# Mixture-of-experts routing on one core: both gates and the first choice's rank travel in the scattered row

## The chip, the cores and the metric

One core of a Trainium2 chip runs the kernel; the metric is the device time of one execution in microseconds (us), the median of the runs. The engines are named as in the profile: PE (TensorE), DVE (VectorE), ACT (ScalarE), POOL (GpSimd) and SP (SyncE, which here only issues DMAs).

## What is computed

A graph attention layer over 8192 tokens, then a feed-forward layer with 8 experts of which each token uses 2. Only the second part is touched by the change:

```python
logits = jnp.einsum('bsd,de->bse', xn, Wr) + br
top_vals, top_idx = jax.lax.top_k(logits, K)          # K = 2
w = jax.nn.softmax(top_vals, axis=-1)
...
for e in range(E):                                     # E = 8
    h = jax.nn.gelu(jnp.einsum('bsd,dh->bsh', xn, W1[e]) + b1[e], approximate=False)
    y_e = jnp.einsum('bsh,hd->bsd', h, W2[e]) + b2[e]
    y = y + y_e * w_full[..., e, None]
return x + y
```

With two choices, the softmax of the two best logits is a sigmoid of their gap for the first choice and a sigmoid of minus the gap for the second. D is 256, the hidden width 512.

## The kernel before

Four stages run one after the other, each a block of five engine programs with a barrier between them: `project`, `attend` (some three quarters of the time), `route` and `experts`.

`route` reads the 8192 rows in 16 chunks `c` of 512 tokens (4 tiles of 128), and pairs the chunks into 8 groups `g` of 8 tiles. Per chunk, DVE takes mean and variance (`measure`, bn_stats at L1111 and bn_aggr at L1116), ACT the root (`root`, L1044), DVE normalises into `r_rows` (`normalise`, L1122 and L1125), PE turns the rows (`turn`, L1228), ACT copies them with gamma and beta (`turned`, L1055), PE multiplies with the router's weights (`scores`, L1238), ACT copies the scores (`scored`, L1066), PE turns them back (`by_token`, L1247) and ACT copies the logits (`read`, L1071). Per group, DVE picks the two best experts of each token (`choose`, 13 small operations, the last of them the gap at L1168), PE counts the places (`positions`, L1256 and L1260), and DVE works out the two slots (`locate`, L1175 to L1181). POOL then scatters: one indirect DMA for each tile and each choice, 128 rows each, 128 such DMAs in all (L1021). A row holds 256 values, the token's number, and at D + 1 the gate; the list of slots in memory has one region for each expert.

There is a single column for the gate. So ACT writes the first choice's gate (`first_gates`, L1078), POOL scatters the group for the first choice, ACT waits until these 8 DMAs have landed and overwrites the column with the second choice's gate (`second_gates`, L1082), and POOL scatters the group again. POOL's loop takes, at step g, the first choice of group g and then the second choice of group g - 1; the second choice of the last group comes after the loop. The order on each engine is written out by hand in the loops over `i` and `c`, and semaphores tie them together.

At the end DVE works out which expert owns each of the 39 tiles of 512 list rows (`r_table`) and SP stores it (L988); SP also blanks the tails of the regions (L985).

`experts` walks the 39 tiles `t`. SP loads 4 x 128 list rows (L1361) and the expert's weights. Each product is taken three times, with operands split in a high and a low part. PE turns the rows (L1529), makes the hidden layer in 4 pieces `m` (L1543) and the output (L1557). ACT copies and takes the Gelu; DVE makes the split parts (`split`, L1490 and L1492; `split_x`, L1483 and L1485) and adds the bias to the output (`with_bias`, L1500). ACT multiplies each row with its gate (`weigh`, L1437, the scale read from column D + 1), and POOL adds the rows to the output by indirect DMAs (L1400).

Of the kernel before, what the change touches and what calls it, by code (L numbers as in the profile page):

```python
# [856 lines left out]
def route(nc, x1_dram, slots, table, gamma, beta, wr, br, N, NS):  # L857
# [13 lines left out]
    with ExitStack() as ctx:  # L871
# [3 lines left out]
        def sem(name):  # L875
            return ctx.enter_context(nc.semaphore(name))
# [44 lines left out]
        table_i = sb("r_table", [P, 2, NS], U32)  # L921
# [31 lines left out]
        s_gate1 = sem("r_first_gates")  # L953
        s_gate2 = sem("r_second_gates")
# [4 lines left out]
        s_sc1 = [sem("r_first_scattered0"), sem("r_first_scattered1")]  # L959
        s_sc2 = sem("r_second_scattered")  # L960
# [11 lines left out]
        def _(sp):  # L972
# [14 lines left out]
            sp.wait_ge(s_table, 2)  # L987
# [5 lines left out]
        def _(pool):  # L993
# [25 lines left out]
            def scatter(g, k, landed):  # L1019
                for t in range(GT * g, GT * (g + 1)):  # L1020
                    nc.gpsimd.indirect_dma_start(out=slots,  # L1021
                                                 out_offset=bass.IndirectOffsetOnAxis(slot[:, k, t:t + 1], 0),
                                                 in_=rows[:, t, :], in_offset=None).then_inc(landed, 16)
# [12 lines left out]
            scatter(NG - 1, 1, s_sc2)  # L1036
            pool.wait_ge(s_sc2, 16 * NT)

        @block.scalar
        def _(act):  # L1040
# [33 lines left out]
            def first_gates(g):  # L1074
                act.wait_ge(s_gap, g + 1)
                if g == 0:
                    act.wait_ge(s_const, 14)
                nc.scalar.activation(rows[:, of(g), D + 1], gap[g % 3][:, :], ACT.Sigmoid).then_inc(s_gate1, 1)  # L1078

            def second_gates(g):  # L1080
                act.wait_ge(s_sc1[g % 2], 16 * GT * (g // 2 + 1))
                nc.scalar.activation(rows[:, of(g), D + 1], gap[g % 3][:, :], ACT.Sigmoid,  # L1082
                                     scale=-1.0).then_inc(s_gate2, 1)

            act.wait_ge(s_const, 1)
            for i in range(NC + 2):
                if i < NC:
                    root(i)
# [5 lines left out]
                if i >= 2 * GROUP + 1 and i % GROUP == 1:  # L1094
                    first_gates((i - 2 * GROUP - 1) // GROUP)
                if i >= 3 * GROUP + 1 and i % GROUP == 1:
                    second_gates((i - 3 * GROUP - 1) // GROUP)
            read(NC - 1)
            first_gates(NG - 1)
            for g in range(NG - 2, NG):  # L1100
                second_gates(g)

        @block.vector
        def _(dve):
# [48 lines left out]
            def choose(g):  # L1153
# [6 lines left out]
                pick(given, 0, one)  # L1160
                done(stt(out=rest[:, :, :], in0=one, scalar=-BIG, in1=given, op0=ALU.mult, op1=ALU.add))
# [4 lines left out]
                if g >= 3:  # L1166
                    dve.wait_ge(s_gate2, g - 2)
# [18 lines left out]
            for c in range(NC):  # L1186
                measure(c)
# [28 lines left out]
            ts(table_i[:, 0, :], found[:, 0, :], float(NE - 1), None, ALU.min).then_inc(s_table, 1)  # L1216
            tt(table_i[:, 1, :], found[:, 1, :], tiles[:, :], ALU.add).then_inc(s_table, 1)
# [67 lines left out]
def experts(nc, slots, table, NS, gamma, beta, w1, b1, w2, b2, out):  # L1285
# [7 lines left out]
    AHEAD = 2  # L1293
    with ExitStack() as ctx:
# [9 lines left out]
        owner = sb("e_owner", [1, 2 * NS], U32)  # L1304
        w1raw = sb("e_w1raw", [P, KD * HID])
# [21 lines left out]
        s_own = sem("e_table_loaded")  # L1327
# [302 lines left out]
```

## Time and profile before

| | us |
|---|---|
| median of 3 runs | 2936.68 |
| lowest and highest | 2933.69, 2940.88 |
| the profiled execution | 2941.23 |
| its span | 2939.5 |
| routing stage, from the span's start | about 2183 to 2420.8 |
| expert stage | about 2420.8 to 2939.5 |

Rows of a timeline give the start, the length, the engine, the line, the operation with the tiles it writes and reads, how many instructions are merged, and in brackets the idle time of the engine just before, with what ended it. Rows of a window give its length, the busy time and number of instructions of each engine, the clock that TensorE was granted (as a share of 2.4 GHz), the share of time in which the DMA engines were busy, and GB/s. Rows of a line give the shortest, median and longest duration in ns.

### The profile page before, as it was taken

To read this page: it belongs to the slowest core of one execution; us is meant where nothing else is said; L and a number is where in the kernel's file an instruction comes from. 1 tells how busy PE (TensorE), PEld (TensorE's weight loads), DVE (VectorE), ACT (ScalarE), POOL (GpSimd) and SP (SyncE) were. 2 spreads that over 40 slices of the span, in tenths; PEclk is the share of its full clock that TensorE was granted. 3 is DMA by queue.
4 is the path that set the end of the run, shared out by engine and by line. 5 is a ranking of instruction groups with operands and counts; after the bars stand their busy time and mean duration, and the time that the engine had idled before them with its cause. 6 is when DMAs were issued, how large, how long until landed. Compare 5 with 4: busy or idle time off the path is not lost. (4 is left out here: it accounts for less than half of the span.)

```text
span 2939.5 us, 101694 instructions
## 1 busy us (share of the span) xinstructions
PE 2630.0 (89%) x44926; PEld 2473.2 (84%) x44926; DVE 2504.3 (85%) x3205; ACT 2423.1 (82%) x3931; POOL 560.3 (19%) x458
## 2 busy tenths in 40 slices
PE   7869999999999999999999999999965509999997
PEld 3669999999999999999999999999952208888886
DVE  6989989999999999989999999999964417777775
ACT  6499999999999999999999999999943305566554
POOL 0000000000000000000000000000003663656565
PEclk9989999999999999999999999999986659999999
DMA  6858667675766667666575666662222347877863
GB/s 148 108 102 159 90 92 89 82 85 76 96 78 80 82 83 95 72 82 81 80 96 67 89 81 83 80 87 37 46 62 91 111 153 179 179 177 176 182 163 86
DMA packets 416092, 300.13 MB, mean 102 GB/s; under 512 B 306428, under 2 KB 376452, under 8 KB 407108
## 3 DMA queue, kind: packets, MB, share of 16 engines
q0 software_dynamic: 43200, 109.24, 31.6%
q1 hardware_dynamic: 372452, 184.39, 29.8%
q8 instruction: 354, 5.80, 0.8%
q14 instruction: 86, 0.70, 0.1%
HBM read 385.01 MB, written 129.30 MB: 175 GB/s over the span
## 5 line engine op out<-in xcount | busy, mean ns | idle before, releaser
L687 ACT ACTIVATE g_step<-src,dsharp 128x512 fp8e4<-128x512 f32 x3072 | 1895.2, 713 | 11.9 <-PE g_acc L844 10.4
L844 PE MATMUL g_acc<-V,g_B 128*128 128x130 f16 (+1 forms) x20480 | 1009.1, 210 | 65.9 <-DVE g_B L751 39.6
L844 PEld LDWEIGHTS g_acc<-V,g_B 128*128 128x128 fp8e4 x20480 | 973.4, 97 | 76.7 <-issue 76.3
L844 PE MATMUL g_acc<-V,g_step 128*128 128x130 f16 (+1 forms) x20480 | 1003.3, 209 | 20.7 <-issue 20.3
L844 PEld LDWEIGHTS g_acc<-V,g_step 128*128 128x128 fp8e4 x20480 | 969.8, 97 | 23.4 <-issue 23.1
L751 DVE TENSOR_TENSOR g_B<-g_step,g_A 128x2048 uint32<-128x2048 uint32 x256 | 584.3, 2283 | 17.0 <-ACT g_A L698 7.3
L757 DVE TENSOR_TENSOR g_step<-g_B,g_A 128x2048 uint32<-128x2048 uint32 x256 | 584.3, 2282 | 1.1
L730 DVE TENSOR_SCALAR g_step<-src,ndst 128x512 fp8e4<-128x512 f32 x1024 | 427.0, 478 | 30.5 <-PE g_acc L844 28.9
L59 POOL DMA_DIRECT2D adj_scratch<-in_adj x128 | 116.7, 913 | 1740.7 <-DVE g_B L751 1671.5
L1400 POOL DMA_INDIRECT out<-e_y,e_rows x156 | 294.3, 1886 | 218.6 <-ACT e_y L1437 162.9
L741 DVE TENSOR_SCALAR g_A<-raw 128x2048 fp8e4<-128x2048 fp8e5 x224 | 272.6, 1217 | 0.0
L1452 ACT ACTIVATE e_hid<-e_psH,e_b1c 128x512 f32<-128x512 f32 x156 | 106.4, 682 | 97.6 <-PE e_psH L1543 97.2
L1557 PE MATMUL e_psY<-e_w2h,e_hidh 128*128 128x256 f32 x624 | 175.0, 280 | 0.0
L1557 PE MATMUL e_psY<-e_w2h,e_hidl 128*128 128x256 f32 x624 | 174.9, 280 | 0.0
L1557 PE MATMUL e_psY<-e_w2l,e_hidh 128*128 128x256 f32 x624 | 174.3, 279 | 0.0
L1021 POOL DMA_INDIRECT slot_scratch<-r_rows,r_slot x128 | 124.3, 971 | 98.8 <-ACT r_rows L1078 61.7
L1543 PE MATMUL e_psH<-e_xTh,e_w1h 128*128 128x512 f32 x312 | 130.3, 418 | 10.4 <-issue 6.1
L1437 ACT ACTIVATE e_y<-e_y,e_rows 128x256 f32<-128x256 f32 x156 | 66.7, 499 | 77.1 <-DVE e_y L1500 77.1
L1543 PE MATMUL e_psH<-e_xTh,e_w1l 128*128 128x512 f32 x312 | 124.1, 398 | 0.0
L1543 PE MATMUL e_psH<-e_xTl,e_w1h 128*128 128x512 f32 x312 | 123.9, 397 | 0.0
L1557 PEld LDWEIGHTS e_psY<-e_w2h,e_hidh 128*128 128x128 f32 x624 | 117.1, 188 | 7.1
L1557 PEld LDWEIGHTS e_psY<-e_w2l,e_hidh 128*128 128x128 f32 x624 | 117.0, 188 | 7.1
(173 smaller groups left out, 1857.3 us busy)
## 6 DMA issues: line engine op xcount, KB each, us to landing
adj_scratch<-in_adj POOLq DMA_DIRECT2D x128, 512.0 KB, 8.8
e_rows<-slot_scratch SPq DMA_DIRECT2D x39, 516.0 KB, 4.1
e_w1raw<-in_L_ffn_W SPq DMA_DIRECT2D x39, 512.0 KB, 5.2
e_w2raw<-in_L_ffn_W SPq DMA_DIRECT2D x39, 512.0 KB, 4.4
src<-src_scratch SPq DMA_DIRECT2D x16, 1024.0 KB, 11.3
p_xin<-in_x SPq DMA_DIRECT2D x16, 512.0 KB, 3.4
out<-g_sums POOLq DMA_DIRECT2D x16, 512.0 KB, 11.6
r_xs<-out SPq DMA_DIRECT2D x16, 512.0 KB, 4.2
```

The source lines that it names most:

```text
L59: pool.dma_start(to[c, m // (CASTS // 2), p0:p0 + P // (CASTS // 2)], adj.rearrange("(k p q) j -> k p q j", q=2, p=P // (CASTS // 2))[k]). ...
L687: last = nc.scalar.activation(step[Q % SETS][:, h, jj, :], src[c % 2][:, h, :], ACT.Sigmoid, bias=dsharp[:, QT * q + jj, h:h + 1], scale=S ...
L730: last = nc.vector.tensor_scalar(step[Q % SETS][:, LAST, jj, :], src[c % 2][:, LAST, :], ndst[:, tile:tile + 1], None, ALU.is_gt, saturate ...
L741: nc.vector.tensor_scalar(to, bits, 0.0, None, ALU.is_gt, saturate=False).then_inc(s_Adve, 1)
L751: nc.vector.tensor_tensor(words(B[Q % PAIR]), words(step[Q % SETS]), many(Q), ALU.bitwise_and).then_inc(s_B, 1)
L757: nc.vector.tensor_tensor(words(step[Q % SETS]), words(B[Q % PAIR]), many(Q), ALU.bitwise_xor).then_inc(s_C, 1)
L844: last = nc.tensor.matmul(acc[:, bank, at:at + hi - lo], mask[:, h, jj, t * P:(t + 1) * P], rows[:, lo:hi], start=(q == 0 and jj == 0 and ...
L1021: nc.gpsimd.indirect_dma_start(out=slots, out_offset=bass.IndirectOffsetOnAxis(slot[:, k, t:t + 1], 0), in_=rows[:, t, :], in_offset=None) ...
L1400: nc.gpsimd.indirect_dma_start(out=out, out_offset=bass.IndirectOffsetOnAxis(rows[t % RING][:, j, D:D + 1].bitcast(U32), 0), in_=y[k][:, j ...
L1452: copy(hid[n % RING][:, :], psH[n % AHEAD][:, :], ACT.Gelu, bias=b1c[t % 2][:, m:m + 1]).then_inc(s_gelu, 1)
L1543: last = nc.tensor.matmul(psH[n % AHEAD][:, :], w[k][:, kd, m * P:(m + 1) * P], x[k][:, kd, :], start=(i == 0), stop=(i == len(products) - 1))
L1557: last = nc.tensor.matmul(psY[k][:, j, :], h[r][:, j * P:(j + 1) * P], w[k][:, m, :], start=(m == 0 and i == 0 and j % 2 == 0), stop=(m == ...
```

## The change

A list row grows from 258 to 260 columns. Column D + 1 now holds the rank of the first choice (8 minus the expert's number), D + 2 the first choice's gate and D + 3 the second's. ACT writes both gates in a row (`gates`), with no wait for a scatter in between, and POOL scatters each group first to its first and then to its second places. DVE writes the rank with one copy more in `choose`. The table gets a third row: for each of the 39 tiles the rank of the expert that owns it, which the expert stage loads into all partitions. There DVE picks the gate in three small operations (`gates`): (first - second) * (rank is mine) + second. Beside this, `measure` of both chunks of a pair, and the two roots, now stand together ahead of the pair, and the gates of a group stand at the start of ACT's step and not at its end.

```diff
-            for g in range(NG):
-                pool.wait_ge(s_nrm, GROUP * (g + 1))
-                pool.wait_ge(s_slot, 2 * g + 1)
-                pool.wait_ge(s_gate1, g + 1)
-                scatter(g, 0, s_sc1[g % 2])
-                if g:
-                    pool.wait_ge(s_slot, 2 * g)
-                    pool.wait_ge(s_gate2, g)
-                    scatter(g - 1, 1, s_sc2)
-            pool.wait_ge(s_slot, 2 * NG)
-            pool.wait_ge(s_gate2, NG)
-            scatter(NG - 1, 1, s_sc2)
-            pool.wait_ge(s_sc2, 16 * NT)
+            for g in range(NG):
+                pool.wait_ge(s_nrm, GROUP * (g + 1))
+                pool.wait_ge(s_gate, g + 1)
+                for k in range(2):
+                    pool.wait_ge(s_slot, 2 * g + k + 1)
+                    for t in range(GT * g, GT * (g + 1)):
+                        nc.gpsimd.indirect_dma_start(out=slots,
+                                                     out_offset=bass.IndirectOffsetOnAxis(slot[:, k, t:t + 1], 0),
+                                                     in_=rows[:, t, :], in_offset=None).then_inc(s_sc, 16)
+            pool.wait_ge(s_sc, 2 * 16 * NT)
...
-            def second_gates(g):
-                act.wait_ge(s_sc1[g % 2], 16 * GT * (g // 2 + 1))
-                nc.scalar.activation(rows[:, of(g), D + 1], gap[g % 3][:, :], ACT.Sigmoid,
-                                     scale=-1.0).then_inc(s_gate2, 1)
+                nc.scalar.activation(rows[:, of(g), D + 2], gap[g % 3][:, :], ACT.Sigmoid)
+                nc.scalar.activation(rows[:, of(g), D + 3], gap[g % 3][:, :], ACT.Sigmoid,
+                                     scale=-1.0).then_inc(s_gate, 1)
 
             act.wait_ge(s_const, 1)
             for i in range(NC + 2):
-                if i < NC:
-                    root(i)
+                if i >= 2 * GROUP + 1 and i % GROUP == 1:
+                    gates((i - 2 * GROUP - 1) // GROUP)
+                if i % GROUP == 0:
+                    for c in range(i, min(i + GROUP, NC)):
+                        root(c)
...
                 pick(given, 0, one)
+                nc.vector.tensor_copy(rows[:, of(g), D + 1], rank[:, 0, :])
...
             for c in range(NC):
-                measure(c)
+                if c % GROUP == 0:
+                    for n in range(c, c + GROUP):
+                        measure(n)
...
+            ts(table_i[:, 2, :].bitcast(F32), found[:, 0, :], -1.0, float(NE), ALU.mult, ALU.add).then_inc(s_table, 1)
...
+            sp.dma_start(owner[:, :], table[:, 0:2 * NS]).then_inc(s_own, 16)
+            sp.dma_start(mine[:, :], table[:, 2 * NS:3 * NS].bitcast(F32).broadcast_to([P, NS])).then_inc(s_mine, 16)
...
                 act.wait_ge(s_yb, t + 1)
+                act.wait_ge(s_gate, GATE * (t + 1))
                 for j in range(TILES):
-                    last = copy(y[k][:, j, :], y[k][:, j, :], ACT.Copy, scale=rows[t % RING][:, j, D + 1:D + 2])
+                    last = copy(y[k][:, j, :], y[k][:, j, :], ACT.Copy, scale=gate[k][:, j:j + 1])
...
+            def gates(t):
+                k, given = t % 2, rows[t % RING]
...
+                tt(gate[k][:, :], given[:, :, D + 2], given[:, :, D + 3], ALU.subtract).then_inc(s_gate, 1)
+                dve.wait_ge(s_gate, GATE * t + 1)
+                nc.vector.scalar_tensor_tensor(out=gate[k][:, :], in0=given[:, :, D + 1], scalar=mine[:, t:t + 1],
+                                               in1=gate[k][:, :], op0=ALU.is_equal,
+                                               op1=ALU.mult).then_inc(s_gate, 1)
+                dve.wait_ge(s_gate, GATE * t + 2)
+                tt(gate[k][:, :], gate[k][:, :], given[:, :, D + 3], ALU.add).then_inc(s_gate, 1)
...
             def with_bias(t):
                 k = t % 2
+                gates(t)
                 dve.wait_ge(s_y, t + 1)
```

Lines of the changed kernel have other numbers; the names are the same. On ACT in the routing stage, a pair of chunks before (`r_std` is the root, `r_rows` a gate):

```order
L1071 ACTIVATE r_logits<-r_psL 128x32 [waits r_logits_in_psum]
L1078 ACT_TABLE_LOAD
L1078 ACTIVATE r_rows<-r_gap 128x8 [waits r_gap_ready]
L1082 ACTIVATE r_rows<-r_gap 128x8 [waits r_first_scattered0]
L1044 ACT_TABLE_LOAD
L1044 ACTIVATE r_std<-r_meanvar,r_eps 128x4 [waits r_aggr_ready]
L1055 ACTIVATE r_xT<-r_psX,r_cols 128x512 [waits r_scores_in_psum,r_xT_in_psum]
```

And of the change:

```order
L1060 ACTIVATE r_logits<-r_psL 128x32 [waits r_logits_in_psum]
L1067 ACT_TABLE_LOAD
L1067 ACTIVATE r_rows<-r_gap 128x8 [waits r_gap_ready]
L1068 ACTIVATE r_rows<-r_gap 128x8
L1044 ACTIVATE r_xT<-r_psX,r_cols 128x512 [waits r_scores_in_psum,r_xT_in_psum]
```

Both gates stand together behind one table load and no longer wait for a scatter; they are now ahead of the pair's second `turned`, and the load for the root follows only at the next pair's head.

On DVE in the routing stage, behind the gap of one group, before:

```order
L1168 TENSOR_TENSOR r_gap<-r_best 128x8
L1111 BN_STATS r_stats<-r_xs 128x6 x4
L1116 BN_AGGR r_meanvar<-r_stats 128x2 x4
L1122 RECIPROCAL r_rstd<-r_std 128x4
L1125 TENSOR_SCALAR r_rows<-r_xs,r_meanvar,r_rstd 128x256 x4
L1175 TENSOR_TENSOR r_place<-r_psW,r_place 128x72
```

And of the change:

```order
L1134 TENSOR_TENSOR r_second<-r_rank,r_rev 128x64
L1149 TENSOR_TENSOR r_both<-r_first,r_second 128x64
L1150 TENSOR_TENSOR r_gap<-r_best 128x8
L1105 RECIPROCAL r_rstd<-r_std 128x4
L1108 TENSOR_SCALAR r_rows<-r_xs,r_meanvar,r_rstd 128x256 x4
L1157 TENSOR_TENSOR r_place<-r_psW,r_place 128x72
```

The statistics of one chunk are gone from between the gap and the normalising; they now stand behind the next `locate`, next to those of the other chunk.

On DVE in the expert stage, one tile of the change (`e_hidl` is the low part of a piece of the hidden layer, `e_gate` the new picked gate, `e_y` the output with its bias):

```order
L1484 TENSOR_TENSOR e_hidl<-e_hid,e_hidh 128x512
L1493 TENSOR_TENSOR e_gate<-e_rows 128x4
L1495 SCALAR_TENSOR_TENSOR e_gate<-e_rows,e_first_rank,e_gate 128x4
L1499 TENSOR_TENSOR e_gate<-e_gate,e_rows 128x4
L1508 TENSOR_TENSOR e_y<-e_psY,e_b2b 128x1024
```

Before, `e_y` (L1500) followed `e_hidl` (L1492) directly.

## Rows read from the trace of the kernel before

**Rows 1.** Windows of the routing stage and of the expert stage

```profile
2183.00:2420.80 237.80, 89.27 (x329) 37.72 (x329) 91.71 (x384) 56.15 (x108) 126.29 (x144) 0.62 0.38 125
2420.80:2939.50 518.70, 485.28 (x3121) 434.83 (x3121) 381.00 (x508) 295.36 (x469) 294.75 (x158) 0.97 0.71 162
```

**Rows 2.** Timeline of POOL, start us, us, instruction, idle before it

```profile
2235.80 1.00 POOL L1021 DMA_INDIRECT slot_scratch<-r_rows,r_slot  x1 [0.30 <-issue]
...
2249.83 0.96 POOL L1021 DMA_INDIRECT slot_scratch<-r_rows,r_slot  x1 [13.03 <-ACT r_rows L1078]
...
2297.30 0.95 POOL L1021 DMA_INDIRECT slot_scratch<-r_rows,r_slot  x1 [3.70 <-ACT r_rows L1078]
...
2344.94 0.95 POOL L1021 DMA_INDIRECT slot_scratch<-r_rows,r_slot  x1 [3.74 <-ACT r_rows L1078]
...
2415.20 0.96 POOL L1021 DMA_INDIRECT slot_scratch<-r_rows,r_slot  x1 [0.30 <-issue]
```

**Rows 3.** Timeline of DVE, one pair of chunks

```profile
2282.12 0.22 DVE L1147 TENSOR_REDUCE r_best<-r_logits 128x8 f32<-128x64 f32 x1 [6.15 <-ACT r_logits L1071]
...
2285.09 0.16 DVE L1168 TENSOR_TENSOR r_gap<-r_best 128x8 f32<-128x8 f32 x1
...
2285.17 1.40 DVE L1111 BATCH_NORM_STATS2 r_stats<-r_xs 128x6 f32<-128x256 f32 x4
...
2287.01 0.14 DVE L1122 RECIPROCAL r_rstd<-r_std 128x4 f32<-128x4 f32 x1
...
2287.19 1.44 DVE L1125 TENSOR_SCALAR r_rows<-r_xs,r_meanvar,r_rstd 128x256 f32<-128x256 f32 x4
...
2294.64 0.23 DVE L1175 TENSOR_TENSOR r_place<-r_psW,r_place 128x72 f32<-128x72 f32 x1 [6.00 <-PE r_psW L1260]
...
2295.41 0.17 DVE L1181 CAST r_slot<-r_slot_f 128x8 uint32<-128x8 f32 x1
...
2296.34 1.41 DVE L1111 BATCH_NORM_STATS2 r_stats<-r_xs 128x6 f32<-128x256 f32 x4
```

**Rows 4.** Timeline of PE, the same pair

```profile
2288.69 1.97 PE L1228 MATMUL r_psX<-r_ident,r_rows 128*128 128x128 f32 x8 [6.07 <-DVE r_rows L1125]
...
2290.59 3.58 PE L1238 MATMUL r_psS<-r_xT,r_wr 128*8 128x512 f32 x4
...
2294.15 0.45 PE L1260 MATMUL r_psW<-r_both,r_ones 128*128 128x64 bf16 x8
```

**Rows 5.** Timeline of ACT, the same pair

```profile
2287.33 1.43 ACT L1055 ACTIVATE r_xT<-r_psX,r_cols 128x512 f32<-128x512 f32 x2
...
2294.21 0.68 ACT L1066 ACTIVATE r_score<-r_psS,r_br 8x512 f32<-8x512 f32 x1 [5.45 <-PE r_psS L1238]
...
2294.98 1.28 ACT L1078 ACT_TABLE_LOAD   x1
...
2296.28 0.22 ACT L1078 ACTIVATE r_rows<-r_gap 128x8 f32<-128x8 f32 x1
...
2298.30 0.30 ACT L1044 ACTIVATE r_std<-r_meanvar,r_eps 128x4 f32<-128x4 f32 x1 [0.41 <-DVE r_meanvar L1116]
```

**Rows 6.** Timeline, end of routing: ACT's last wait, SP's store of the table

```profile
2385.53 0.22 ACT L1082 ACTIVATE r_rows<-r_gap 128x8 f32<-128x8 f32 x1 [22.89 <-DMA slot_scratch<-r_rows,r_slot]
...
2376.02 0.50 SPq L988 DMA_DIRECT2D owner_scratch<-r_table  x1
```

**Rows 7.** Timeline of one expert tile, then lines L1492 and L1400, 2500 to 2900 us

```profile
2598.70 1.77 POOL L1400 DMA_INDIRECT out<-e_y,e_rows  x1 [0.30 <-issue]
...
2600.71 1.22 DVE L1500 TENSOR_TENSOR e_y<-e_psY,e_b2b 128x1024 f32<-128x1024 f32 x1 [1.68 <-PE e_psY L1557]
...
L1492 DVE TENSOR_TENSOR e_hidl<-e_hid,e_hidh x128: 691/692/695, 2503.2 to 2899.0; 128x512 fp32r<-128x512 f32 x128
...
L1400 POOL DMA_INDIRECT out<-e_y,e_rows x129: 1552/1772/2306, 2498.5 to 2899.3; - x129
```

**Rows 8.** Timeline of SP at the expert stage's start

```profile
2421.09 0.24 SPq L1365 DMA_DIRECT2D e_gamma_beta<-in_L_ffn_gamma  x1
```

More of the change, by code:

```diff
@@ L920, in route @@
         found = sb("r_found", [P, 2, NS])
-        table_i = sb("r_table", [P, 2, NS], U32)
+        table_i = sb("r_table", [P, 3, NS], U32)
         fill_i = sb("r_fill", [P, NE], U32)
@@ L952, in route @@
         s_slot = sem("r_slots_ready")
-        s_gate1 = sem("r_first_gates")
-        s_gate2 = sem("r_second_gates")
+        s_gate = sem("r_gates")
         s_table = sem("r_table_ready")
@@ L1017, in _ @@
             pool.wait_ge(s_const, 14)
[L1019 to L1023, printed above, removed]
             for g in range(NG):
                 pool.wait_ge(s_nrm, GROUP * (g + 1))
-                pool.wait_ge(s_slot, 2 * g + 1)
-                pool.wait_ge(s_gate1, g + 1)
-                scatter(g, 0, s_sc1[g % 2])
-                if g:
-                    pool.wait_ge(s_slot, 2 * g)
-                    pool.wait_ge(s_gate2, g)
-                    scatter(g - 1, 1, s_sc2)
-            pool.wait_ge(s_slot, 2 * NG)
-            pool.wait_ge(s_gate2, NG)
-            scatter(NG - 1, 1, s_sc2)
-            pool.wait_ge(s_sc2, 16 * NT)
+                pool.wait_ge(s_gate, g + 1)
[6 more added lines that the diff above has]
+            pool.wait_ge(s_sc, 2 * 16 * NT)
         @block.scalar
@@ L1072, in read, with gates @@
                                      ACT.Copy).then_inc(s_lg, 1)
-            def first_gates(g):
+            def gates(g):
                 act.wait_ge(s_gap, g + 1)
@@ L1093, in _ @@
                     read(i - 3)
[L1094 to L1097, printed above, removed]
             read(NC - 1)
-            first_gates(NG - 1)
-            for g in range(NG - 2, NG):
-                second_gates(g)
+            gates(NG - 1)
         @block.vector
@@ L1293, in experts @@
     AHEAD = 2
+    GATE = 3
     with ExitStack() as ctx:
@@ L1304, in experts @@
         owner = sb("e_owner", [1, 2 * NS], U32)
+        mine = sb("e_first_rank", [P, NS])
+        gate = [sb(f"e_gate{k}", [P, TILES]) for k in range(2)]
         w1raw = sb("e_w1raw", [P, KD * HID])
@@ L1327, in experts @@
         s_own = sem("e_table_loaded")
+        s_mine = sem("e_first_ranks_loaded")
+        s_gate = sem("e_gate_steps")
         s_colps = sem("e_cols_in_psum")
@@ L1362, in load_rows @@
                              slots_v[bass.ds(at, 1)].rearrange("u p t f -> p (u t) f")).then_inc(s_rows[t % RING], 16)
-            sp.dma_start(owner[:, :], table).then_inc(s_own, 16)
+            sp.dma_start(owner[:, :], table[:, 0:2 * NS]).then_inc(s_own, 16)
+            sp.dma_start(mine[:, :], table[:, 2 * NS:3 * NS].bitcast(F32).broadcast_to([P, NS])).then_inc(s_mine, 16)
             sp.dma_start(gb[0:KD, :], gamma.rearrange("(k p) -> k p", p=P)).then_inc(s_gb, 16)
@@ L1586, in layer @@
     spare = NE * (N + CH)
-    slots = nc.dram_tensor("slot_scratch", [spare + (NE - 1) * CH, D + 2], F32, kind="Internal").ap()
-    table = nc.dram_tensor("owner_scratch", [1, 2 * NS], U32, kind="Internal").ap()
+    slots = nc.dram_tensor("slot_scratch", [spare + (NE - 1) * CH, D + 4], F32, kind="Internal").ap()
+    table = nc.dram_tensor("owner_scratch", [1, 3 * NS], U32, kind="Internal").ap()
     with ExitStack() as graph:
```

13 lines of the change are left out of this document (7 added, 6 removed).

## The prediction

> **What bounds the kernel now.** I read the windows first. The routing stage takes 237.8 us, the expert stage 518.7 us [rows 1], and the change leaves the 2183 us ahead of them as they are, but for a wider blank row. In the routing stage no engine is full: DVE 91.7 of 237.8 us, PE 89.3, POOL 126.3, and TensorE's granted clock is 0.62, between its levels of 1.2 and 2.4 GHz, against 0.97 in the expert stage [rows 1]. So I took timelines, POOL's first, since its last scatter (2415.20, 0.96 long) comes just ahead of the barrier at 2420.8 [rows 2].
>
> A scatter takes 0.96 us and 0.30 us pass to the next [rows 2]: 1.26 us each. POOL comes to rest six times: 13.03 us behind the first 8 scatters, then about 3.7 us once a pair, always for ACT's gate [rows 2]. From 2344.94, the start of the sixth group, to the end it never rests: the last of these 56 scatters begins at 2415.20, so (2415.20 - 2344.94) / 55 = 1.277 us each, a little over 1.26 because a few are longer [rows 2]. Two things therefore set the stage's end: when the sixth group becomes ready, and how many scatters are left then. 56 are left because the second choice of the fifth group is still owed (8), and three groups follow with 16 each.
>
> What sets the time of the sixth group is the loop of a pair of chunks: (2344.94 - 2297.30) / 2 = 23.8 us [rows 2]. Its links run through DVE, PE and ACT: DVE's pick (2282.12 to 2285.17), the statistics (to 2287.01), the normalising (1.6 us) [rows 3], PE's turn (1.97), scores (3.58) and positions (0.45) [rows 4], DVE's locate (2294.64 to 2296.34), statistics again, and so on [rows 3]. POOL needs only 16 x 1.26 = 20.2 us for a pair, and waits for the rest.
>
> In the expert stage PE is busy 485.3 of 518.7 us [rows 1]. DVE sits idle 1.68 us ahead of the bias of each tile, until PE has finished the output [rows 7].
>
> **The change, part by part.**
>
> *The order of the scatters.* Both places of a group now follow each other, so at the sixth group nothing is owed: 48 scatters are left instead of 56. 8 x 1.277 = 10.2 us less, all of it on the path, because POOL runs without a rest from there on. The groups ahead gain nothing: they still wait for the loop, 20.2 against 23.8 us.
>
> *The gates earlier.* Until now ACT's gate comes last at the start of a group: it ends at 2296.28 + 0.22 = 2296.50 and POOL issues at 2297.30, 0.80 later [rows 2, 5]; DVE had the first slots at 2295.41 + 0.17 = 2295.58 [rows 3]. With the gates ahead of ACT's `turned` they are ready soon after the gap (2285.09 [rows 3]), so POOL goes 0.80 us behind the slots: 0.9 us less, once, since it shifts every group alike.
>
> *The rank's copy on DVE.* Six of the eight stand ahead of the sixth group, each in the loop. No such copy is in the trace. The nearest row is the gap, as wide: 0.16 us long, but the next instruction starts 0.08 behind its start [rows 3]. Bounds 6 x 0.08 = 0.5 and 6 x 0.16 = 1.0 us; I take 0.5, since nothing waits for the copy itself.
>
> *The statistics and roots in pairs.* Per pair, one block of statistics (2285.17 to 2287.01, 1.8 us [rows 3]) leaves the stretch from pick to normalising and joins that from locate to normalising. Both are links of the same loop, so its sum stays. The second root then comes late, 0.3 us behind the second statistics, and `turned` (1.43 us [rows 5]) behind it; but DVE's normalising (1.6) and PE's turn (1.97 [rows 4]) of the same time last 3.6 us, twice that. At the start one block is put ahead of an early normalising (+1.8) and another taken from ahead of the first locate (-1.8). Sum 0, bounds -1.8 and +1.8.
>
> *ACT's order.* The number of table loads stays, two for a pair (1.28 us each [rows 5]). The load for the gates falls in the time in which DVE picks (3.0 us), since a load does not wait for what its activation waits for: that for the root was over at 2297.89 and the root began at 2298.30, when the statistics came [rows 5]. `turned` of the pair's second chunk is now queued behind the gates. With 0.4 us for both and 1.43 for itself it is done 1.9 us behind the gap, while PE is not free for the scores before DVE's normalising and its own turn, 3.6 us behind it. Cost 0, with 1.7 us of cover.
>
> *The last groups.* `turned` of the last chunk now waits behind the seventh group's gates, so behind its pick, and the last `scores` with it. From the sixth group's first slots to the seventh's the links are: rest of locate 0.8, normalising 1.6, turn 2.0, scores 3.6, ACT's two copies 0.9, pick 3.0, gates 0.4, `turned` 1.4, scores 3.6, copies 0.9, positions 0.5, locate's first half 0.9 [rows 3 to 5], 19.6 us in all. POOL asks for them 16 x 1.27 = 20.3 us behind. Cover 0.7 us, cost 0; this is the thinnest cover of the sum. The table goes out some 4 us later than 2376.02 [rows 6], far from the end. ACT's wait of 22.9 us for a landed scatter [rows 6] goes, but POOL never felt it: cost 0.
>
> *The expert stage.* Three operations of 128 x 4 per tile. The gap row gives 0.16 us each, and with a wait between them I take 0.2: 0.6 us, inside the 1.68 us in which DVE waits for PE [rows 7]. Cost 0. Without this cover it would be 39 x 0.6 = 23 us, because the tile's chain runs on from the bias over ACT to the next hidden layer. The load of the ranks is one issue more on SP, ahead of gamma (0.24 us for such an issue [rows 8]); it lies in the time in which SP waits for the table itself. Bounds 0 and 0.3 us, I take 0.2. Rows of 1040 bytes instead of 1032 are 0.8% more bytes at a DMA share of 0.71 [rows 1]: 0.
>
> A row against a rule: DVE's L1492, which has two operands in SBUF, takes 691 to 695 ns in all 128 cases, although POOL's indirect DMAs of 1.55 to 2.31 us run beside many of them [rows 7]. DVE's small operations should be as little disturbed. The Trainium skill (SBUF — State Buffer, Who interferes with whom) says that a DVE instruction with two SBUF inputs contends with a GpSimd instruction that reads SBUF, and that the one which comes second is blocked for the whole instruction of the other. By that rule, if these DMAs count as such readers, the new operations could not start before POOL's fourth DMA ends; the trace so far does not agree. What this would cost is the first rival.
>
> **Sum.** -10.2 - 0.9 + 0.5 + 0 + 0.2 = -10.4 us. The profiled execution took 2941.23 us, 4.6 over the median of 2936.68, so it would take 2930.8; against the median the forecast is 2926.3 us. With all bounds at one end the sum is -12.4, at the other -8.0 us. A difference of 0.3% is 8.8 us, about what a measurement of this kernel can tell from no change; the forecast is just beyond it.
>
> **The rivals.**
>
> *1. POOL blocks the new operations in the expert stage.* The fourth DMA of a tile runs to 2598.70 + 1.77 = 2600.47 [rows 7]. Blocked until then, the three operations end at 2601.07, and the bias starts 0.36 us later than at 2600.71 [rows 7]; were POOL's DMAs in their turn only 0.2 us longer, all 0.6 us would fall behind PE's end. At 39 x 0.36 = 14 us the gain is gone (2940.3, no change); at 39 x 0.6 = 23.4 the kernel is slower, 2936.7 - 10.4 + 23.4 = 2949.7. It decides from 10.4 / 39 = 0.27 us a tile; from 19.2 / 39 = 0.49 us on it is slower by over 0.3%. Against it: the constant 691 to 695 ns. Chance 0.08: 0.05 for slower, 0.03 for no change.
>
> *2. The loop of a pair grows.* If the load and both gates were not hidden (1.28 + 0.4 us), each of the five loops up to the sixth group would be 1.7 us longer: 5 x 1.7 = 8.4, and 2926.3 + 8.4 = 2934.7, no change. For it: three more instructions ahead of `turned`. Against it: the cover of 1.7 us and the load that ran ahead of its wait. Chance 0.10.
>
> *3. Another end behind POOL's.* If the last groups came late by more than the 0.7 us, or the landing of the scatters or SP's blanking set the stage's end, part of the 10 us stays; half gives 2931.5, no change. Chance 0.06.
>
> **How the numbers follow.** The forecast has the rest, 0.76. Its sum lies 1.6 us beyond the bound of 8.8, medians of few runs move by 1 to 2 us (the three shown span 7), and its own bounds reach -8.0; so I give 0.52 to faster by over 0.3% and 0.24 to within it. A few hundredths of rivals 2 and 3 are faster too. Faster 0.54, same 0.40, slower 0.06. The range from 2921 to 2936 takes in the bounds, the scatter of medians, and rivals 2 and 3, and leaves out rival 1 and a tail at either end.
>
> **What would show it.** Right: POOL rests some 3 us ahead of each of the groups two to six, then 48 scatters in a row of which the last ends near 2405; the pair's loop at 23.9 us; the three operations on `e_gate` inside DVE's wait and the bias still directly behind PE's end, tiles 12.56 us apart; the barrier about 10 us earlier. Wrong: a loop over 24.5 us; a rest of POOL ahead of group seven or eight; an `e_gate` operation over 0.5 us long or tiles over 12.7 us apart.

## The result and the profile after

The changed kernel takes 2926.74 us (median of 17 runs, 2923.97 to 2937.01) against 2936.68 us (17 runs): a ratio of 0.9969, interval 0.9961 to 0.9978, so 9.9 us less. The forecast was 2926.3 us. Its profiled execution took 2926.7 us, with a span of 2925.0. The total came out as forecast, but parts of it did not, and what they missed went in opposite directions.

The windows of the routing stage and of the expert stage after the change, with the columns of [rows 1]:

```profile
2180.90:2410.30 229.40, 88.63 (x329) 37.62 (x329) 92.17 (x393) 55.91 (x108) 125.39 (x144) 0.62 0.39 130
2410.30:2925.00 514.70, 477.63 (x3121) 431.09 (x3121) 398.85 (x625) 294.67 (x469) 293.92 (x158) 0.97 0.72 164
```

Against [rows 1] (with the ends taken at the barriers, 237.64 and 518.68) the routing stage is 8.2 us shorter, where 10.6 was forecast, and the expert stage 4.0 us, where it was to be 0.2 longer. Another 2.3 us lie ahead of the routing stage, which the change hardly touches. These two profiles are 14.5 us apart, more than the medians, mostly because the first of them ran 4.5 us above its median. In the second row the columns to read are the second and the fourth: PE is busy 7.7 us less with the same 3121 instructions at the same granted clock of 0.97, and DVE has 117 instructions more, 3 for each of 39 tiles.

POOL's timeline after, the first scatter behind each rest, the first of group seven (2359.77) and the last one:

```profile
2223.00 1.20 POOL L1023 DMA_INDIRECT slot_scratch<-r_rows,r_slot  x1 [31.97 <-DVE r_slot L1163]
...
2244.86 0.96 POOL L1023 DMA_INDIRECT slot_scratch<-r_rows,r_slot  x1 [1.68 <-DVE r_slot L1163]
...
2268.24 0.96 POOL L1023 DMA_INDIRECT slot_scratch<-r_rows,r_slot  x1 [3.46 <-DVE r_slot L1163]
...
2291.88 0.95 POOL L1023 DMA_INDIRECT slot_scratch<-r_rows,r_slot  x1 [3.71 <-DVE r_slot L1163]
...
2315.65 0.96 POOL L1023 DMA_INDIRECT slot_scratch<-r_rows,r_slot  x1 [3.83 <-DVE r_slot L1163]
...
2339.48 0.96 POOL L1023 DMA_INDIRECT slot_scratch<-r_rows,r_slot  x1 [3.89 <-DVE r_slot L1163]
...
2359.77 0.96 POOL L1023 DMA_INDIRECT slot_scratch<-r_rows,r_slot  x1 [0.36 <-DVE r_slot L1163]
...
2388.31 0.96 POOL L1023 DMA_INDIRECT slot_scratch<-r_rows,r_slot  x1 [7.01 <-issue]
...
2406.02 0.96 POOL L1023 DMA_INDIRECT slot_scratch<-r_rows,r_slot  x1 [0.30 <-issue]
```

Three things stand in these rows. POOL now waits for DVE's slots and no longer for ACT's gate [rows 2]. The pair's loop is what it was, 23.8 us (2291.88, 2315.65, 2339.48). And there is a rest that nothing in the forecast had: 7.01 us ahead of the 114th scatter, the second of group eight, with no releaser ("issue"). From the sixth group to the last scatter before, 70.26 us pass [rows 2]; now 66.54, which is 47 steps of 1.273 and the 6.7 us by which this rest is longer than the usual 0.30.

DVE's timeline: locate of the fourth group, and from the pick of the sixth group the copy of the rank with the operation behind it, and the gap.

```profile
2290.12 0.23 DVE L1157 TENSOR_TENSOR r_place<-r_psW,r_place 128x72 f32<-128x72 f32 x1 [5.65 <-PE r_psW L1245]
...
2290.90 0.17 DVE L1163 CAST r_slot<-r_slot_f 128x8 uint32<-128x8 f32 x1
...
2328.47 0.17 DVE L1144 COPY r_rows<-r_rank 128x8 f32<-128x8 f32 x1
2328.55 0.22 DVE L1145 SCALAR_TENSOR_TENSOR r_rest<-r_first,r_logits 128x64 f32<-128x64 f32 x1
...
2330.23 0.16 DVE L1150 TENSOR_TENSOR r_gap<-r_best 128x8 f32<-128x8 f32 x1
```

The slots are there at 2291.07 and POOL issues at 2291.88, 0.81 us behind; the forecast had 0.80. Behind the copy the next operation starts after 0.08 us, as behind the gap. ACT's timeline of the same pick shows both gates right behind the gap. The load of their table was over at 2328.45, 1.98 us ahead of the first of them: it ran while ACT waited for the gap.

```profile
2327.17 1.28 ACT L1067 ACT_TABLE_LOAD   x1
2330.43 0.22 ACT L1067 ACTIVATE r_rows<-r_gap 128x8 f32<-128x8 f32 x1 [1.98 <-DVE r_gap L1150]
2330.54 0.20 ACT L1068 ACTIVATE r_rows<-r_gap 128x8 f32<-128x8 f32 x1
2330.64 1.43 ACT L1044 ACTIVATE r_xT<-r_psX,r_cols 128x512 f32<-128x512 f32 x2
```

The expert stage: one tile on DVE with the bias of the next, and POOL's last indirect DMA of the same time:

```profile
2586.41 0.16 DVE L1493 TENSOR_TENSOR e_gate<-e_rows 128x4 f32<-128x4 f32 x1
2586.60 0.22 DVE L1495 SCALAR_TENSOR_TENSOR e_gate<-e_rows,e_first_rank,e_gate 128x4 f32<-128x4 f32 x1
2586.86 0.17 DVE L1499 TENSOR_TENSOR e_gate<-e_gate,e_rows 128x4 f32<-128x4 f32 x1
2588.06 1.23 DVE L1508 TENSOR_TENSOR e_y<-e_psY,e_b2b 128x1024 f32<-128x1024 f32 x1 [1.03 <-PE e_psY L1565]
...
2600.53 1.23 DVE L1508 TENSOR_TENSOR e_y<-e_psY,e_b2b 128x1024 f32<-128x1024 f32 x1 [1.04 <-PE e_psY L1565]
```

```profile
2586.15 1.77 POOL L1391 DMA_INDIRECT out<-e_y,e_rows  x1 [0.30 <-issue]
```

The new operations take 0.6 us of the 1.68 in which DVE waited for PE [rows 7]; 1.03 are left, and PE is still what ends the wait. But the two biases are 12.47 us apart, not 12.56: the tile became shorter, although nothing was taken from it.

### The profile page after: what moved, and what is told of

It is laid out like the page before. It is cut to its first block and busy times, and to the rows that moved or that the text cites. A ratio compares the mean times of both kernels' runs of the same rounds, so it can differ in the third digit from the quotient of the medians.

```text
span 2925.0 us, 101890 instructions
## 1 busy us (share of the span) xinstructions
PE 2621.2 (90%) x44926; PEld 2468.6 (84%) x44926; DVE 2522.6 (86%) x3331; ACT 2421.5 (83%) x3931; POOL 558.9 (19%) x458
## 5 line engine op out<-in xcount | busy, mean ns | idle before, releaser
L844 PEld LDWEIGHTS g_acc<-V,g_step 128*128 128x128 fp8e4 x20480 | 968.4, 97 | 23.9 <-issue 23.6
L1429 ACT ACTIVATE e_y<-e_y,e_gate 128x256 f32<-128x256 f32 x156 | 66.8, 499 | 74.5 <-DVE e_y L1508 74.5
```

The costliest lines, as they stand in the source:

```text
L844: last = nc.tensor.matmul(acc[:, bank, at:at + hi - lo], mask[:, h, jj, t * P:(t + 1) * P], rows[:, lo:hi], start=(q == 0 and jj == 0 and ...
```

## The experiments

Each kernel ran beside the kernel before on the same chip. "Routing" and "expert" are the lengths of the two stages in its profile; the last column is the rest of POOL ahead of the 114th scatter, in us.

| kernel | ratio to before (interval) | median us | routing | expert | rest |
|---|---|---|---|---|---|
| before, again | one run | 2936.87 | 235.94 | 518.23 | none |
| changed, again | 0.9972 (0.9963 to 0.9981) | 2930.80 | 230.29 | 514.63 | 7.02 |
| scatters in the old order | 0.9993 (0.9984 to 1.0002) | 2936.06 | 237.67 | 514.80 | 3.50 |
| no pick | 0.9984 (0.9975 to 0.9993) | 2935.03 | 229.63 | 519.04 | 7.49 |
| before, padded | 0.9995 (0.9986 to 1.0004) | 2937.89 | 238.05 | 515.13 | none |
| changed, 32 bytes on | one run | 2932.80 | 231.45 | 517.04 | 7.03 |
| three semaphores | 0.9955 (0.9942 to 0.9969) | 2925.49 | 224.73 | 516.49 | none |
| pick one chunk later | 0.9915 (0.9901 to 0.9929) | 2913.97 | 214.21 | 515.37 | 3.30 |
| both of these | 0.9908 (0.9893 to 0.9923) | 2912.24 | 213.30 | 517.13 | none |
| statistics single | 0.9970 (0.9959 to 0.9981) | 2928.89 | 229.19 | 516.39 | 6.56 |
| gates at the end | one run | 2926.73 | 226.86 | 516.59 | 3.40 |
| semaphore changed at 104 | one run | 2924.59 | 225.80 | 516.22 | none |

**Both kernels again.** The first question was whether the shorter tile belongs to the change or to the chip.

> The kernel before once more, for its profile on the chip of this call. In the two first profiles the tiles of the expert stage were 12.56 us apart before and 12.47 after, 0.09 us a tile or some 3.4 us over the stage, which no term of the prediction holds. Theory 1 (the chip or the run sets this pace, not the change): tiles here at the same distance as in the changed kernel of this call, within 0.03 us. Theory 2 (the change makes the tiles shorter): 12.56 here against 12.47 there. Routing stage: no rest of POOL over 1 us between its last 56 scatters.

> The changed kernel once more. Its first profile had one rest of 7.01 us between two scatters near the end of routing, with nothing waited for. If this rest belongs to the change, it is there again, within 1 us, and the ratio is 0.9965 (2926.5 us); if it was an accident of that execution, the last scatter stands 61 us behind the start of the sixth group and the routing stage is 7 us shorter in this profile. Tiles of the expert stage: see the run of the kernel before.

On one chip the tiles are 12.56 us apart before and 12.47 after, and the stage 518.23 and 514.63 us long. It belongs to the change. The rest of 7 us is there again as well. In this pair of profiles the routing stage is 5.7 us shorter and the expert stage 3.6, while the stages ahead of them take 3.1 us more, so 6.2 us in all.

**The order of the scatters alone.** The changed kernel with POOL's old order:

```diff
             for g in range(NG):
...
+                scatter(g, 0)
+                if g:
+                    pool.wait_ge(s_slot, 2 * g)
+                    scatter(g - 1, 1)
+            pool.wait_ge(s_slot, 2 * NG)
+            scatter(NG - 1, 1)
```

> The change with one part undone: POOL scatters the first places of group g and then the second places of group g - 1, as before, so 56 scatters are left at the sixth group instead of 48. My theory (the 8 scatters fewer behind the sixth group are the gain): the last 56 scatters take 71.2 us, the routing stage is 10.2 us longer than in the changed kernel, and the ratio to the kernel before is 0.9997 (0.9 us for the earlier gates, less 0.5 for the copy of the rank); the rival (the gain came from statistics, roots and gates in another order) says 0.997, as for the whole change. If the rest of 7 us in the changed kernel has to do with its burst of scatters and is gone here, it is only some 3 to 4 us longer than the changed kernel.

The stage takes 237.67 us, 7.4 to 8.3 more than in the two profiles of the changed kernel, and the time is that of before within the interval. The changed kernel's interval, 0.9963 to 0.9981, lies wholly below this one's, so the order of the scatters is the gain. It is less than 10.2 because the rest at the 114th scatter, the same place in the count but another group, is 3.50 us here and 7.0 there:

```profile
2342.06 0.96 POOL L1019 DMA_INDIRECT slot_scratch<-r_rows,r_slot  x1 [3.89 <-DVE r_slot L1170]
...
2397.52 0.96 POOL L1019 DMA_INDIRECT slot_scratch<-r_rows,r_slot  x1 [3.50 <-issue]
...
2415.27 0.96 POOL L1019 DMA_INDIRECT slot_scratch<-r_rows,r_slot  x1 [0.31 <-issue]
```

**Without the pick.** The three operations are gone, and ACT scales each row with column D + 2, so that second choices are weighed with the wrong gate.

```diff
-                act.wait_ge(s_gate, GATE * (t + 1))
...
-                    last = copy(y[k][:, j, :], y[k][:, j, :], ACT.Copy, scale=gate[k][:, j:j + 1])
+                    last = copy(y[k][:, j, :], y[k][:, j, :], ACT.Copy, scale=rows[t % RING][:, j, D + 2:D + 3])
...
-                tt(gate[k][:, :], given[:, :, D + 2], given[:, :, D + 3], ALU.subtract).then_inc(s_gate, 1)
...
```

> The change without the three operations on e_gate: the expert stage takes column D + 2, the first choice's gate, for every row, so the second choices get the wrong weight. My theory (they lie in DVE's wait for PE): same time as the changed kernel within 1 us, tiles at the same distance, DVE's wait ahead of the bias 1.68 us again instead of 1.03. The rival (they cost something on the tile's chain, by the wait on ACT or otherwise): shorter by 39 times what they cost, 4 us for 0.1 us a tile.

There is less work, and yet the kernel is 4 us longer than with it. Many tiles are about 12.51 us apart, and five 12.87 to 12.97, as the last of these:

```profile
2567.45 1.23 DVE L1497 TENSOR_TENSOR e_y<-e_psY,e_b2b 128x1024 f32<-128x1024 f32 x1 [1.64 <-PE e_psY L1554]
2579.70 1.22 DVE L1497 TENSOR_TENSOR e_y<-e_psY,e_b2b 128x1024 f32<-128x1024 f32 x1 [1.64 <-PE e_psY L1554]
2592.57 1.23 DVE L1497 TENSOR_TENSOR e_y<-e_psY,e_b2b 128x1024 f32<-128x1024 f32 x1 [1.97 <-PE e_psY L1554]
```

The idle time ahead of the bias is back at 1.64, so the pick lay inside it. What makes this kernel slower was not settled: with the pick gone ACT no longer waits for the gate and reads its scale from the list rows, and DVE's wait for these rows now stands directly ahead of the bias, so the run changes more than one thing. Its output products are as close together as in the changed kernel (0.1156 us), so it says nothing against the place of PE's operands, and the next pair asks for that alone. The padded kernel of that pair has no pick either, and its tiles are as far apart as with it: that is the cleaner evidence that the pick costs nothing.

**The place of PE's operands.** The wider rows and the two new tiles push all that is allocated behind them in SBUF by 224 to 352 bytes. The kernel before got two unused tiles of just that size, and the changed kernel one of 32 bytes:

```diff
+        sb("e_pad", [P, NS + 17])
...
+        sb("e_pad_behind_rows", [P, 2 * TILES * RING])
```

```diff
+        sb("e_pad", [P, 8])
```

> The kernel before with two unused tiles in the expert stage (56 floats a partition ahead of the weights, 32 behind the rows), so that every operand of PE lies at the same address as in the changed kernel, 224 to 352 bytes further; nothing else is changed. In four profiles of kernels with the new places, PE's second products started 0.1157 us apart, in both of the kernel before 0.1178. Theory 1 (the place of the operands sets this pace): 0.1157 here, tiles 12.47 us apart, expert stage 514.7 instead of 518.4 us, ratio 0.9987. Theory 2 (the three operations on e_gate or another part of the change does it): 0.1178, 12.56, 518.4, ratio 1.0000.

> The changed kernel with an unused tile of 32 bytes a partition ahead of the expert stage's weights, so that all operands of PE lie 32 bytes further. If the pace of the second products hangs on whether operands start at a multiple of 64 bytes (so it is in the changed kernel, and not in the kernel before), they are 0.1178 us apart here and the expert stage takes 518 us; if the shift by some hundred bytes or the change itself was it, 0.1157 and 514.7.

The windows of the expert stage, of the kernel before once more and of the padded one, and two biases of the padded one:

```profile
2416.87:2935.10 518.23, 485.00 (x3121) 434.78 (x3121) 380.38 (x508) 294.90 (x469) 293.37 (x158) 0.97 0.71 162
```

```profile
2418.87:2934.00 515.13, 478.50 (x3121) 431.54 (x3121) 380.40 (x508) 295.00 (x469) 293.63 (x158) 0.97 0.72 163
```

```profile
2585.26 1.22 DVE L1502 TENSOR_TENSOR e_y<-e_psY,e_b2b 128x1024 f32<-128x1024 f32 x1 [1.66 <-PE e_psY L1559]
2597.74 1.23 DVE L1502 TENSOR_TENSOR e_y<-e_psY,e_b2b 128x1024 f32<-128x1024 f32 x1 [1.58 <-PE e_psY L1559]
```

Nothing but addresses differs in the program, and PE is busy 6.5 us less. The two profiles are of different chips, but the chip is not the cause: tiles are 12.56 us apart in both profiles of the kernel before, and 12.46 to 12.47 (medians) in this kernel and in all ten profiles with the new places and the pick, on three chips at least. The starts of the products show where; first of the kernel before, then of the padded one, PE's timeline in a stretch of output products:

```profile
2601.41 0.28 PE L1557 MATMUL e_psY<-e_w2h,e_hidh 128*128 128x256 f32 x1
...
2602.47 0.28 PE L1557 MATMUL e_psY<-e_w2h,e_hidh 128*128 128x256 f32 x1
```

```profile
2600.39 0.28 PE L1559 MATMUL e_psY<-e_w2h,e_hidl 128*128 128x256 f32 x1
...
2601.07 0.28 PE L1559 MATMUL e_psY<-e_w2h,e_hidl 128*128 128x256 f32 x1
```

Nine steps take 1.06 us, 0.118 each; six take 0.68, 0.113 each. Over the stretch from 2600 to 2700 us the mean distance is 0.1177 us before (0.1178 in the first profile), 0.1157 changed, 0.1160 padded and 0.1153 with 32 bytes more. The hidden layer's products (128x512) come closer too, from 0.233 to 0.230 us. From the first bias to the last it takes 471.8 and 471.5 us before, 468.3 padded and 468.5 changed. So the place does it in the profile. The time of the padded kernel, 0.9995, does not resolve it: its interval holds both 1.0 and the 0.9989 that 3.1 us would give. What about the place matters stays open. That operands should start at multiples of 64 bytes falls with the 32 bytes, which left this pace as it was (468.8 us from the first bias to the last). That kernel's stage is 2.4 us longer than the changed one's all the same. Most of this lies ahead of the first bias, which comes 31.0 us behind the barrier there and 28.9 in the changed kernel; over all profiles it is anything between the two, and why stays open.

**The rest at the 114th scatter.** All scatters of the changed kernel count on one semaphore; before there were three, and no such rest. So the changed kernel was given three again, as before, and later a second one that takes over at the 105th scatter:

```diff
-                                                     in_=rows[:, t, :], in_offset=None).then_inc(s_sc, 16)
+                                                     in_=rows[:, t, :], in_offset=None).then_inc(s_sc[0 if k else 1 + g % 2], 16)
```

```diff
+                                                     in_=rows[:, t, :], in_offset=None).then_inc(s_sc[(16 * g + 8 * k) // 104], 16)
```

> The changed kernel, its scatters counted by three semaphores as before (first places in turn on two, second places on a third) instead of one. All four profiles of kernels that count on one have a rest of POOL ahead of its 114th scatter (7.0 to 7.5 us, 3.5 with the old order), and the kernel before has none. Theory 1 (the one semaphore makes the rest): no rest, routing stage 223 us instead of 230, ratio 0.9948. Theory 2 (the rest comes with the wider row or with scatters that nobody waits for in between): rest of 7 us at the 114th, ratio as for the changed kernel, 0.997.

> The changed kernel with the first 104 scatters counted by one semaphore and the last 24 by a second. If the rest of 7 us comes because more than 113 scatters count on the same semaphore (some bound on one semaphore), there is none here, routing stage 223 to 225 us. If it comes by the number of scatters of the stage or by the time at which POOL arrives there, it is at the 114th again. If it comes whenever a long run counts on one semaphore and only mixing them avoids it, a rest stands at another number.

(Both also wait for each semaphore at the end.) The rest is gone in both, with 48 scatters in a row from the sixth group on; of the kernel with three semaphores:

```profile
2340.96 0.96 POOL L1023 DMA_INDIRECT slot_scratch<-r_rows,r_slot  x1 [3.92 <-DVE r_slot L1164]
...
2400.78 0.96 POOL L1023 DMA_INDIRECT slot_scratch<-r_rows,r_slot  x1 [0.30 <-issue]
```

That is 59.82 us from the sixth group to the last scatter, 10.4 less than before [rows 2]: the term of 10.2 us, measured without the rest. The gain is shown in the stage, 224.73 and 225.80 us against 229.19 to 231.45 in the four profiles of kernels that have the pick and a rest of about 7 us. In the time it is not resolved: 0.9955 lies below 0.9972, but the intervals overlap. The rest thus needs more than 113 scatters that count on one semaphore; it is not tied to the group, to the engine's order or to the number of scatters as such.

Its length follows what is in flight. In the changed kernel, the 10 us up to two microseconds behind the 114th scatter (2388.31), in 40 slices of 0.25 us, the busy share of the DMA engines in tenths:

```profile
DMA  9904999932479998996410000000000000000094
```

The last traffic ends near 2385.8, and 2.5 us later POOL goes on. In all eight profiles that have the rest, the scatter comes 2.3 to 2.5 us behind the last traffic, whether the rest is 3.3 or 7.5 us long. The long ones are those in which the blanking of the regions' tails, 8 transfers of 520 KB that SP issues between 2366.4 and 2376.4, is still landing. With the pick one chunk later they are issued from 2331.1 to 2340.8, more than 30 us ahead of the 114th scatter, and the rest is 3.30. That POOL waits for an empty queue there is the reading of this pattern; no run was made to test it.

**The pick one chunk later.** The loop of 23.8 us is long by its order: DVE's pick, PE's positions and ACT's gates stand in the same pair as the normalising that the next scores need. Moving `choose`, `positions`, `locate` and `gates` by one chunk lets the next chunk's work go ahead of them. On DVE:

```diff
-                if c >= 2 * GROUP and c % GROUP == 0:
-                    choose((c - 2 * GROUP) // GROUP)
-                if c >= 2 * GROUP and c % GROUP == 1:
-                    locate((c - 2 * GROUP) // GROUP)
+                if c > 2 * GROUP and c % GROUP == 1:
+                    choose((c - 2 * GROUP) // GROUP)
+                if c > 2 * GROUP and c % GROUP == 0:
+                    locate((c - 2 * GROUP - 2) // GROUP)
```

> The changed kernel with choose, positions, locate and gates of each group one chunk later in the loops of DVE, PE and ACT, so that DVE no longer stands waiting for logits of which the last came in behind a product of the next chunk. My theory of the loop (23.8 us a pair because DVE, PE and ACT hand on to each other twice per pair): the loop falls under POOL's 20.3 us, POOL starts some 5 us later and then never rests ahead of a group, routing stage 9 us shorter than the changed kernel's, ratio 0.994. The rival (the loop is long by its work, not by its order): still some 3.5 us of rest ahead of each group, and the later start costs 5 us, ratio 0.9985.

> Both together on top of the changed kernel: choose, positions, locate and gates one chunk later, and the scatters counted by three semaphores. If the rest of 3.3 us at the 114th scatter, which stayed in the kernel with the later pick, goes with the one semaphore, the routing stage takes 214.2 - 3.3 = 210.9 us, with 128 scatters 1.27 us apart and no rest at all, and the ratio is 0.9915 - 0.0011 = 0.990 (some 2910 us). If the rest has another cause it stays, 214 us and 0.9915.

The first scatter comes 3.4 us later than in the changed kernel, and then POOL never waits for a group. Its only rest is the one at the 114th scatter, and that goes with three semaphores. Of the kernel with the later pick alone:

```profile
2373.27 0.96 POOL L1023 DMA_INDIRECT slot_scratch<-r_rows,r_slot  x1 [3.30 <-issue]
...
2390.98 0.96 POOL L1023 DMA_INDIRECT slot_scratch<-r_rows,r_slot  x1 [0.30 <-issue]
```

Now POOL itself bounds the stage: in the kernel with both edits 127 steps from the first to the last scatter take 162.1 us, 1.277 each. The two edits together take 2912.24 us (0.9908) and beat both kernels; the second edit beside the first is within the intervals, 0.9915 and 0.9908. The stage was 213.3 us and not the 210.9 expected. Of the 2.4 us, 0.6 is a later first scatter, 0.6 lies in longer steps between scatters, 0.9 between the last scatter and the barrier (5.1 us against 4.25), and 0.3 is the usual gap, which had been counted as rest.

**The statistics one by one, and the gates at the end.** Two parts of the change undone alone:

```diff
-                if c % GROUP == 0:
-                    for n in range(c, c + GROUP):
-                        measure(n)
+                measure(c)
...
-                if i % GROUP == 0:
-                    for c in range(i, min(i + GROUP, NC)):
-                        root(c)
+                if i < NC:
+                    root(i)
```

```diff
-                if i >= 2 * GROUP + 1 and i % GROUP == 1:
-                    gates((i - 2 * GROUP - 1) // GROUP)
                 if i % GROUP == 0:
...
+                if i >= 2 * GROUP + 1 and i % GROUP == 1:
+                    gates((i - 2 * GROUP - 1) // GROUP)
             read(NC - 1)
```

> The changed kernel with statistics and roots chunk by chunk again, as before. My theory (a block of statistics only changes its place in the loop, whose sum stays): pair's loop 23.8 us, sixth group's first scatter at the same distance from the stage's start as in the changed kernel within 1 us, ratio 0.997. The rival (pairing gives something by itself): a loop longer than 24.1 us, or the sixth group over 1 us later.

> The changed kernel with the gates of a group at the end of ACT's step again, behind read, as before. The prediction's term of 0.9 us for earlier gates says: POOL's first scatter of a group is released by ACT's gate and starts 1.7 us behind the slots instead of 0.8, routing stage 0.9 us longer. The rest at the 114th scatter stays at 7 us. The rival (the slots alone set the start): 0.8 us behind the slots, no difference.

With the statistics single nothing moves: the loop is 23.9 us, the sixth group starts 158.91 us into the stage against 158.55, the stage is 229.19 against 229.40. With the gates at the end POOL again waits for ACT, now 1.88 us behind the slots (2291.56 to 2293.44), 1.07 more than in the changed kernel:

```profile
2291.39 0.17 DVE L1163 CAST r_slot<-r_slot_f 128x8 uint32<-128x8 f32 x1
```

```profile
2293.44 0.96 POOL L1023 DMA_INDIRECT slot_scratch<-r_rows,r_slot  x1 [3.77 <-ACT r_rows L1068]
...
2386.31 0.96 POOL L1023 DMA_INDIRECT slot_scratch<-r_rows,r_slot  x1 [3.40 <-issue]
```

The stage was nevertheless shorter, 226.86 us, and the expectation of a longer one missed: the rest at the 114th scatter was 3.40 us and not 7, since the traffic ahead of it ended at 2383.9 already. Of the 2.5 us by which the stage is shorter than in the first profile of the changed kernel, the shorter rest alone would give 3.6. One run cannot turn this into a better kernel.

## Why the forecast was near, point by point

- **The order of the scatters, -10.2 us: right as a term.** 48 scatters in a row took 10.4 us less where no rest came between. With the old order the changed kernel falls back to the time of before. (The prediction counted six rests of POOL behind the first scatters; there are five, 13.03 and four of 3.69 to 3.74. No term rests on the count.)
- **The rest at the 114th scatter: missed.** The prediction said "48 scatters in a row", and costed the counting of all scatters on one semaphore at nothing. It took 6.7 us back. Its third rival had another end behind POOL's; this was a stop of POOL itself, from nothing that it named.
- **The gates earlier, -0.9 us: right for the wait.** POOL goes 0.81 us behind the slots; with the gates last, 1.88. The first scatter comes 42.1 to 43.5 us into the stage in the three profiles with the old program, 41.3 to 42.1 in six with the changed order, and 43.1 with the gates last. At the sixth group this can no longer be told from the spread: 159.53 with the gates last lies among the six.
- **The rank's copy, +0.5 us: right.** 0.08 us each.
- **The start of the sixth group.** These two terms make 0.4 us less; the first pair of profiles shows 3.2 (161.76 to 158.55). More than half of that is chance: the three profiles with the old program have 159.8 to 162.0, the six 158.2 to 161.2, and their means are 1.5 apart. The 8.2 us of the stage are thus -10.4 for the scatters, +6.7 for the rest, -3.2 for that start and -1.3 from the last scatter to the barrier (5.6 us before, 4.3 now).
- **From the last scatter to the barrier: a term that the prediction did not have.** It is 5.6 to 5.8 us in the three profiles of the old program, 4.2 to 4.4 in all eight that count on one semaphore, and 5.0 to 5.1 in the three with two or three. So counting on one semaphore costs 6.7 us at the 114th scatter and gives some 0.8 back at the end.
- **Statistics in pairs, ACT's order, 0: right**, by the run with the statistics and roots undone and by the loop of 23.8 us.
- **The last groups, a cover of 0.7 us: almost none was left.** Group seven's first scatter came 0.36 us behind the one before it, released by DVE's slots, against 0.30 from scatter to scatter [rows 2]. From the sixth group's first slots to the seventh's it took 20.3 us (2338.68 to 2358.96) and not 19.6. The cost was 0.06 us, but a wait of 1 us more in that chain would have been on the path.
- **The picks of the gate, 0: right**, and the first rival fell. All 39 tiles have the three operations at 155 to 225 ns, also where POOL's indirect DMA runs from 2586.15 to 2587.92 over all three. By the rule of the Trainium skill (SBUF — State Buffer, Who interferes with whom) they would have had to wait for its end, if such a DMA counts as a GpSimd instruction that reads SBUF; they did not, and the measurement decides.
- **The load of the ranks, +0.2 us.** It is one issue of 0.36 us on SP, and PE's first hidden layer comes 12.45 us behind the barrier against 12.33: 0.1.
- **The expert stage, 0: missed.** It became 4.0 us shorter; the place of PE's operands alone gave 3.1 to 3.5 of that in the padded kernel. The prediction asked what wider rows and more tiles cost in DMA bytes and in SP's issues, and not what they shift.

So the total is near by luck. One miss of 6.7 us for the rest stands against two others, 3.1 to 4.0 us for the expert stage and 1.3 for the end of the routing stage. What they leave, 1.4 to 2.3 us, is no more than the spread of the sixth group's start with one order of the stage (3.0 us), and the gains by the medians, 9.9 us at first and 8.2 with both kernels again, differ by about as much. With three semaphores, the kernel that has the 48 scatters in a row that the prediction described, the median of 5 runs is 13.0 us below that of before.

## What to carry to other kernels

Before a gain is booked for a queue that now runs without a stop, count what the change makes it count: a second semaphore for some of 128 scatters made the routing stage some 5 us shorter here, though the time of the kernel does not resolve it. A change that adds or widens a tile also moves all tiles behind it, so a padded copy of the kernel before is the fair comparison. And where a loop through several engines sets the pace while each of them is half idle, move one consumer by a step before shaving instructions: that gave 0.5% beyond the change.

## What the runs showed of the hardware

- POOL rests 3.3 to 7.5 us ahead of the 114th indirect DMA that counts on one semaphore with steps of 16 (113 of them are 1808), and goes on 2.3 to 2.5 us behind the last DMA traffic, in all eight profiles with one semaphore. With the count split over two or three semaphores it does not rest there, in three profiles of the changed kernel's forms and three of the kernel before.
- PE's products of 128x256 follow each other every 0.1178 or every 0.1157 us at a granted clock of 0.97, by where their operands lie in SBUF; which part of the place matters is open.
- ACT's load of a table runs while the activation behind it waits: it ends at 2328.45, and the first gate starts at 2330.43, 0.04 us behind the gap's end.
- DVE's operations of 128x4 with operands in SBUF take 155 to 225 ns beside POOL's indirect DMAs, and the 128x512 ones 691 to 695.
